# A graph-attention kernel on eight cores: where ScalarE copies the transposed probabilities in the first edge block, and when it rounds the second ffn weight half of a step

## What was changed

Two things move in the list of steps. First, in step 6 of layer 0 of each group (the first edge block) ScalarE does the first of the four gain-and-bias pieces, then the copy of the transposed probabilities, then the other three pieces; before, it did all four and then the copy. Second, in layer 1 of group 1 the steps that rounded two weight halves at their end (steps 2, 4, 5 and 7) round one, and the other is rounded in the next step behind its exponential (after step 7, behind the last step). `PREP_L1` is (0, 1, 2, 1, 2, 2, 0, 2). The number of halves and their order stay; the low part of a deferred half, and the load that follows it, come one step later with it.

```diff
+    late_preps = []
@@ attention_steps, the loop over the steps
         if u == 6:
-            out.append(("turned", "edge", g, 0))
+            out.append(("turned_first", "edge", g, 0))
         prep_lo()
         has_prev = v > 0 or (u == 0 and not first)
         if has_prev:
             finish(unit - 1)
+        if u == 6:
+            out.append(("turned", "edge", g, 0))
         if v:
             out.append(("exp", unit))
+            prep(late_preps.pop() if late_preps else 0)
...
         if last:
-            prep(1 if layer == 0 else PREP_L1[v])
+            prep(1 if layer == 0 else min(PREP_L1[v], 1))
+            if layer and PREP_L1[v] > 1:
+                late_preps.append(PREP_L1[v] - 1)
...
     if last:
+        prep(late_preps.pop() if late_preps else 0)
         prep_lo()
@@ ScalarE
-            def turn_hi(kind, g, b):
+            def turn_hi(kind, g, b, columns=range(KT)):
...
-                for k in range(KT):
+                for k in columns:
                     last_k = nc.scalar.activation(turned[what][:, k * P:(k + 1) * P], src[:, k * P:(k + 1) * P],
                                                   ACT.Identity, bias=shift[:, k:k + 1], scale=gain[:, k:k + 1])
-                last_k.then_inc(s_turned[what], 1)
+                if columns[-1] == KT - 1:
+                    last_k.then_inc(s_turned[what], 1)
...
+                elif step[0] == "turned_first":
+                    turn_hi(*step[1:], range(1))
                 elif step[0] == "turned":
-                    turn_hi(*step[1:])
+                    turn_hi(*step[1:], range(1, KT) if step[1] == "edge" and step[3] == 0 else range(KT))
```

## What the kernel has to compute

```python
h = jnp.maximum(_layernorm(x, axis=-1), 0.0)          # x: (64, 128, 512)
x = x + gnn(h, adj)                                    # adj: (64, 128, 128), 0 or 1

def gnn(pe, incidence):                                # 8 heads of 64
    n2e_mask = incidence.transpose(0, 2, 1)
    eq, nk, nv = lin(pe, n2e_q), lin(pe, n2e_k), lin(pe, n2e_v)
    edge = ln(attn(eq, nk, nv, n2e_mask) + pe, norm1)          # layer 0
    nq, ek, ev = lin(pe, e2n_q), lin(edge, e2n_k), lin(edge, e2n_v)
    node = ln(pe + attn(nq, ek, ev, incidence), norm2)         # layer 1
    f = gelu(lin(node, ffn_w1), approximate=False)             # 512 -> 2048
    return ln(node + lin(f, ffn_w2), norm3)                    # 2048 -> 512
```

## Baseline

| | before |
|---|---|
| time, median of 3 (lowest to highest) | 399.46 us (399.34 to 399.67) |
| time of the profiled execution | 399.66 us |
| its span on the slowest core (all cores) | 397.6 us (396.9 to 397.6) |
| granted TensorE clock, all cores | 0.995 to 0.999 |
| PE busy | 386.3 us (97%) |
| DVE busy | 232.2 us (58%) |
| ACT busy | 174.6 us (44%) |
| POOL busy | 108.1 us (27%) |
| values' matmuls waiting for the copy, profiled core | 1.7 us in 3 waits, longest 1.2 us |
| the same from 195 to 245 us, seven other cores | 0 to 0.7 us |

### One profiled run, no edit

The page is one execution under the profiler, slowest core; times in us unless marked ns, Lnnn a source line. Parts: engine busy times, 40 slices in busy tenths (PEclk is TensorE's granted clock), DMA queues, the critical chain, the costliest instruction groups (busy, mean ns, idle before and its releaser), DMA issues. The chain is left out here.

```text
span 397.5 us, 6565 instructions; the slowest of 8 cores (396.9 to 397.6 us)
## 1 busy us (share of the span) xinstructions
PE 386.3 (97%) x2380; PEld 312.8 (79%) x2380; DVE 232.2 (58%) x623; ACT 174.6 (44%) x312; POOL 108.1 (27%) x152
## 2 busy tenths in 40 slices
PE   7999999999999999999999999999999999999993
PEld 7788876878777777788787778888888888888882
DVE  4734877551655388864377567655882866312166
ACT  3535648644345566766546576422421101111032
POOL 3610044420022333440003242002960219900002
PEclk9999999999999999999999999999999999999999
DMA  7987001130013234371213323336200015000002
GB/s 210 288 249 206 2 28 28 52 82 2 0 28 93 67 107 109 96 193 34 53 54 83 123 84 88 103 81 108 104 0 0 28 53 127 7 0 0 2 0 106
DMA packets 18319, 30.59 MB, mean 77 GB/s; under 512 B 2032, under 2 KB 4080, under 8 KB 18288
## 3 DMA queue, kind: packets, MB, share of 16 engines
q1 hardware_dynamic: 18288, 30.18, 28.0%
HBM read 27.03 MB, written 3.15 MB: 76 GB/s over the span
## 5 line engine op out<-in xcount | busy, mean ns | idle before, releaser
L652 POOL TENSOR_TENSOR row<-row,h_row 128x256 f32<-128x256 f32 x32 | 25.9, 808 | 130.9 <-DVE row L929 130.9
L800 ACT ACTIVATE proj_k<-bank,bias_up 128x512 f32<-128x512 f32 x24 | 16.5, 689 | 79.5 <-PE bank L1036 79.5
L1036 PE MATMUL bank<-hT_hi,w_q_hi 128*128 128x512 f32 x96 | 39.6, 412 | 0.0
L1036 PE MATMUL bank<-hT_hi,w_q_lo 128*128 128x512 f32 x96 | 37.6, 391 | 0.0
L1036 PE MATMUL bank<-hT_lo,w_q_hi 128*128 128x512 f32 x96 | 37.5, 391 | 0.0
L954 DVE CAST act_hi<-proj_k 128x512 fp32r<-128x512 f32 x24 | 14.7, 614 | 37.4 <-PE bank L1055 36.5
L911 DVE CUSTOM_DVE_ANT_0 prob<-bank,mask 128x128 f32<-128x128 f32 x128 | 29.6, 286 | 4.4 <-PE bank L1095 4.3
L756 ACT ACTIVATE probT<-bank 128x512 f32<-128x512 f32 x32 | 19.1, 596 | 24.5 <-PE bank L1104 24.4
L767 ACT ACTIVATE prob<-prob 128x512 f32<-128x512 f32 x32 | 20.1, 627 | 14.5 <-DVE prob L915 14.3
L956 DVE TENSOR_TENSOR act_lo<-proj_k,act_hi 128x512 fp32r<-128x512 f32 x24 | 22.4, 935 | 0.8
L915 DVE TENSOR_TENSOR prob<-prob,peak 128x512 f32<-128x512 f32 x32 | 22.2, 692 | 1.1
(11 more groups left out here) (203 smaller groups left out, 1020.0 us busy)
## 6 DMA issues: line engine op xcount, KB each, us to landing
x_row<-in_ffn_w SPq DMA_DIRECT2D x32, 256.0 KB, 3.0
h_row<-in_x SPq DMA_DIRECT2D x18, 256.0 KB, 3.1
val_v<-in_x SPq DMA_DIRECT2D x8, 256.0 KB, 3.9
x_row<-in_x SPq DMA_DIRECT2D x6, 256.0 KB, 4.7
proj_q<-in_w_v SPq DMA_DIRECT2D x4, 256.0 KB, 6.4
proj_ek<-in_w_q SPq DMA_DIRECT2D x1, 1024.0 KB, 10.8
val_ev<-in_w_k SPq DMA_DIRECT2D x1, 1024.0 KB, 12.9
proj_q<-in_w_q SPq DMA_DIRECT2D x1, 1024.0 KB, 9.4
```

The lines of the kernel that those rows point to most:

```text
L652: nc.gpsimd.tensor_tensor(dst, dst, parity_heads(h_row[b % 2][:, :], par), ALU.add).then_inc(s_add, 1)
L800: nc.scalar.activation(act_f(f), ps_tile[n % 2][:, :], ACT.Gelu, bias=bias_up[:, t:t + 1]).then_inc(s_gelu, 1)
L1036: last = nc.tensor.matmul(ps_tile[n % 2][:, :], lhsT, rhs, start=(k == 0 and i == 0), stop=(k == KT - 1 and i == 2))
```

## Expected

TensorE, busy for 97% of the span, was taken as the bound, so only its gaps counted. +0.7 us from the deferred halves and -0.2 us from the edge block gave +0.5 us: 399.9 us, range 399.0 to 400.9.

## On the chip

New time over old: 1.0027, so close to no change.

The changed kernel takes 400.76 us (median of 9 executions), the kernel before in the same series 399.67 us (median of 9). The ratio is 1.0027, with a 95% interval of 1.0014 to 1.0040: slower by 0.27%. Two of the nine executions of the changed kernel (434.98 and 452.45 us) and one of the nine before (451.95 us) were slow ones, with one die at a lower clock; the ratio goes by the others, whose medians are 400.62 and 399.66 us.

What follows compares the result with a forecast made beforehand.

Steps and rivals of the forecast that it cites:

- The step on the old wait: Layer 1 of group 1, step 6: with one weight half left before the copy, TensorE's 1.20 us wait should go.
- The step on the new wait: Step 6's late subtraction delays the deferred half's load; next values start at 234.8 to 235.7 us instead of 234.52.
- The step on the edge block: Group 1's first edge block: moving the copy behind the first piece removes the values' 0.26 us wait, counted as -0.2 us.
- The trade of old wait against new: Layer 1 of group 1: 1.2 us given back and 0.3 to 1.2 us more lost, +0.7 us in the middle.
- The way to the other side: Fastest transfer, slack in later halves, only removed waits remain: 398.6 us; faster by over 0.2% had chance 0.14.

Runs made afterwards that it cites:

- the half at the end of step 6: The changed kernel, but the weight half deferred out of step 5 is rounded behind step 6's evacuation, not its exponential: 402.08 us, ratio 1.0054.

## Looking back

### Why the prediction was right, and where one of its steps failed

The forecast was a small loss, 399.9 us and a range of 399.0 to 400.9 us. The measured 400.76 us lies inside, near the upper end, and the direction was right. But within 0.2% had been given the larger chance (0.54, slower 0.32), and it became slower by 0.27%. The sum was too small: +0.5 us was forecast, and the two medians differ by 1.09 us (0.96 us between the medians of 400.62 and 399.66 us). The mechanism of the loss was right; what came near the forecast in size did so partly by luck, as told below.

**The main cause.** A deferred weight half needs a buffer that VectorE frees with its subtraction, and in step 6 of group 1's layer 1 that subtraction stands behind a shift (VectorE masks the scores of the next unit and subtracts their maxima). So the load is issued late, ScalarE stands 2.71 us in front of the half (profiled execution, core 4), and the layer-norm apply, an evacuation and the copy for TensorE stand behind it: the attention-value matmuls of step 7 wait 0.9 to 1.6 us on the eight cores. The deferral without the reordered edge block took 402.28 us, 1.0047 of the kernel before (1.0028 to 1.0065), with the same wait. With both parts of the change kept and only step 6's subtractions moved ahead of the shift, the waits in this layer were gone on all cores, and the kernel took 399.55 us, 0.9994 of the kernel before (0.9985 to 1.0003).

**The step on the old wait held for the profiled execution.** It said that the copy of step 6, which stood behind a weight half that waited for its load, would come earlier and TensorE's wait of 1.20 us would go. On core 4 the values of step 6 started at 229.64 instead of 230.55 us, with no wait. But the 1.20 us was no fixed cost of the kernel: two loads ahead of that copy had taken 4.3 and 4.8 us. In the kernel with only the edge block changed, where layer 1 has the steps of before, the same two took 3.1 and 3.4 us on this core, and none of the eight cores waited.

**The step on the new wait held in its mechanism; its times fit only in part.** It laid the chain from the rows of before: subtraction at 229.07 us, load landing at 232.4 to 233.3 us, next values at 234.8 to 235.7 us. In the changed kernel the same core shows the subtraction at 228.99, the deferred half at 232.56 and the values at 235.00 us. The durations between the operations could be taken from before: from the start of the half to the values it was 2.44 us, where 2.45 us had been added up. That the clock times agree is in part luck. Layer 1 started 0.37 us later on this core than before; counted from its first values, the forecast was 27.98 to 28.9 us and the measured 27.81 us, as the subtraction came 0.45 us earlier in the layer (21.80 against 22.25 us). For this core the forecast was 0.3 to 1.2 us lost on top of the 1.2 us given back, and it lost 0.11 us up to the values of step 7. On the load's release the Trainium skill, "DMA: Bandwidth & Descriptors", section "Anatomy of one DMA — SWDGE (gpsimd) path", says that the transfer engines themselves don't wait on semaphores, and that such a wait is spent on the issuing sequencer before dispatch. The trace agrees for this load, which SyncE issues: it starts at 229.7 us, as the first subtraction ends, and not before.

**The step on the edge block failed.** In the first edge block of group 1 the values waited 0.26 us for the copy behind four gain-and-bias pieces, and the forecast counted -0.2 us for moving the copy behind the first piece. The wait went from the values and came back as 0.25 us in front of the next transposes, which need the exponential, and the exponential still followed all four gain-and-bias pieces and the copy. With this part alone the kernel took 0.9998 of before (0.9990 to 1.0007). For group 0 the forecast had argued just so, that the next operation waits for an exponential anyway; in group 1 that argument was not made, because before the change the transposes showed no idle time there. They had none there because the values' own wait stood in front of them.

**The trade of old wait against new was sized from the wrong core.** The sum took it on core 4: 1.2 us given back, then 0.3 to 1.2 us lost on top, +0.7 us in the middle. But core 4 had the longest old wait. The other seven had 0 to 0.7 us to give back in this layer, and they got the same late load. Over the eight cores the waits rose from 0.41 to 1.23 us on average, by 0.82 us. That this lies near the +0.7 us of the sum is luck: the sum meant core 4. From the first values of the layer to the ffn's first down matmul, core 4 lost 0.09 us (35.25 to 35.34), and core 7, which had no wait before, 1.35 us (34.14 to 35.49).

**The way to the other side did not open.** The strongest rival in the forecast said that a fastest transfer and slack in the later halves would leave only the removed waits, at 398.6 us. The transfer of the deferred half did land in 2.8 to 2.9 us on core 4, close to the fastest of before (2.6 us), and still the wait was 1.32 us.

**What stays open.** Whether the deferral with the earlier subtraction beats the kernel before is not shown by the time: its ratio of 0.9994 has 1 inside its interval. The mean of the eight core spans is lower, 396.73 us against 397.09 us over the executions that the ratio counts (10 and 22), but the metric is the slowest core. How the measured loss splits exactly between the wait and other things is not settled either: the mean span of the profiled executions rose by 0.66 us. The clock falling on single cores, told below, is not what moved the median: of the seven executions of the changed kernel that the ratio counts, only the one at 402.47 us has a core under 0.995, and the other six lie at 400.21 to 401.09 us.

### What to carry to other kernels

When an operation that waits for a transfer is moved to relieve the one behind it, follow it to its new place and ask what frees its buffer and where that stands on its own engine: here the release stood behind a shift of about 1.5 us on VectorE, and moving it ahead of that shift was worth the whole loss. A wait in the trace of the slowest core may be the largest of all cores, and it may be that of one execution whose loads landed late, so what a trade gives back is read on every core, and if possible in a second execution, and what it costs too. And a wait of a quarter of a microsecond in front of one operation is only a gain if the next operation's input comes earlier as well.

### What the runs showed of the hardware that was not expected

TensorE's clock fell after short idle times, on single cores. In the kernel with the half at the end of step 6, TensorE stood idle 1.69, 1.90 and 2.08 us before the last values on cores 0, 1 and 4, and their granted clock then was half for about three microseconds. The windows view of core 4; the columns are the stretch in us, its length, the busy time (and instructions) of PE, PEld, DVE, ACT and POOL, the granted clock, the DMA share and GB/s:

```profile
238.00:240.00 2.00, 0.25 (x2) 0.00 (x0) 0.18 (x1) 0.84 (x2) 0.00 (x0) 1.00 0.48 137
240.00:241.00 1.00, 0.67 (x16) 0.67 (x16) 0.51 (x1) 0.98 (x3) 0.00 (x0) 0.80 0.00 0
241.00:242.00 1.00, 1.00 (x8) 0.79 (x5) 0.61 (x2) 1.00 (x1) 0.00 (x0) 0.50 0.45 41
242.00:243.00 1.00, 1.00 (x3) 0.78 (x3) 0.05 (x1) 0.99 (x3) 0.73 (x1) 0.50 0.58 221
243.00:244.00 1.00, 1.00 (x4) 0.74 (x3) 0.96 (x2) 1.00 (x3) 0.00 (x0) 0.50 0.00 0
244.00:245.00 1.00, 1.00 (x6) 0.82 (x5) 0.90 (x4) 1.00 (x2) 0.00 (x0) 0.99 0.00 0
```

TensorE's own timeline in this stretch shows both levels, 1.2 GHz in the first two lines and 2.4 GHz in the last two:

```profile
241.79 0.63 PE L1049 MATMUL bank<-hT_lo,w_v_hi 128*128 128x512 f32 x1
242.21 0.63 PE L1049 MATMUL bank<-hT_hi,w_v_lo 128*128 128x512 f32 x1
...
244.44 0.40 PE L1049 MATMUL bank<-hT_hi,w_v_lo 128*128 128x512 f32 x1
244.67 0.39 PE L1049 MATMUL bank<-hT_hi,w_v_hi 128*128 128x512 f32 x1
```

Start to start, a matmul of 512 columns takes 0.42 to 0.43 us at 1.2 GHz and 0.23 us at 2.4 GHz. The Trainium skill, "TensorE: Matmul & The Clock Gate", section "Wait — 56ns, not 53.3ns?", gives 426.7 ns for this at the low level, and the trace agrees; for the high level it gives 215.7 ns, where this kernel shows about 230 ns, and the measured figure is the one that counts here. From the last values to the first down matmul core 4 took 5.03 us instead of 3.48 us in the changed kernel (239.05 to 242.53): the idle time of 2.08 us cost about 1.55 us once more.

An idle time of this length does not always do it. In the kernel with the deferral alone TensorE stood idle 1.97 us on core 7 and kept its full clock, and in the kernel with the half at the end of step 6 it kept it after 1.61 us on core 3. Executions in which single cores were longer at a slightly lower mean clock exist of the changed kernel too: one took 402.47 us, with two cores at 400.0 and 400.4 us (clock 0.992 and 0.991) and the other six at 397.5 to 398.3 us (0.995 to 0.998). The three executions of the deferral alone at 402.2 to 402.9 us had their slowest core at 400.1 to 400.8 us, in two of them at a clock of 0.991 and 0.992, in the third at 0.996. Each kernel has a trace of one execution only. That in the two it was the same fall of the clock behind the step 7 wait is likely and not shown; in the third, and in the four executions of the half at the end of step 6 at 401.31 to 402.28 us, the mean clock was 0.995 or more on every core, so there something else was longer. A load that landed late again would fit, and is not shown.
